# Triangle layers: the tile turned back by transposes ahead of W2, x's transposes beside the probabilities', and the second layer's last scale and bias applied in the convolution

### What does this kernel compute?

```python
# triangle layer, called twice (L0, L2); H = 8 heads of 32 channels, N = 64
scores = einsum('bilhd,bljhd->biljh', q, k) / sqrt(32)
att = softmax(scores, axis=2)
out = einsum('biljh,bilhd,bljhd->bijhd', att, v1, v2)
h = x_in + out.reshape(B, N, N, E) @ Wo
h = layer_norm(h, ln_agg_g, ln_agg_b)             # (h - mean) * rsqrt(var + 1e-5) * g + b
mlp = relu(h @ W1 + b1) @ W2 + b2
return layer_norm(mlp + h, ln_out_g, ln_out_b)
...
# convolution: 3x3 depthwise with the centre tap set to zero, plus x
return conv_general_dilated(x, k * mask, padding='SAME', feature_group_count=256) + x
```

### Which lines change?

Three things change in the triangle layers. The tile hT, which PE adds to the output of W2 by multiplying with the identity, is written first by two transposes, and W2's matmuls are accumulated on it. PE's two transposes of the next pair's x move from between units 8 and 9 to behind unit 10, directly ahead of the transposes of the probabilities. And 1/sqrt(var + eps) starts from exp(-0.5 ln(var + eps)) on ACT in place of a square root on ACT and a reciprocal on DVE, with one table set loaded ahead of the loop that serves both functions. In the second triangle layer the scale and bias of the last norm are left to the convolution, where ACT applies them as it copies the transposed x into the padded image; the store then waits for ACT's normalised tile and not for POOL.

```diff
-def triangle_layer(nc, consts, x, w, out, name):
+def triangle_layer(nc, consts, x, w, out, name, scaled):
...
-                        sp.wait_ge(s["out_ready"], after(m))
+                        sp.wait_ge(s["out_ready"] if scaled else s["on_ready"], after(m))
...
                             pe.wait_ge(s["on_ready"], after(old - 1))
+                            for k in range(KC):
+                                nc.tensor.matmul(psum[:, X, k * P:k * P + P], hT[:, k * P:k * P + P], eye, is_transpose=True,
+                                                 start=(k == 0), stop=False, skip_group_check=True)
                             for f in range(FC):
-                                nc.tensor.matmul(psum[:, X, 0:E], reluT[:, f * P:f * P + P], w2[:, f, :],
-                                                 start=(f == 0), stop=False, skip_group_check=True)
-                            for k in range(KC):
-                                mm = nc.tensor.matmul(psum[:, X, k * P:k * P + P], hT[:, k * P:k * P + P], eye,
-                                                      start=False, stop=(k == KC - 1), skip_group_check=True)
+                                mm = nc.tensor.matmul(psum[:, X, 0:E], reluT[:, f * P:f * P + P], w2[:, f, :],
+                                                      start=False, stop=(f == FC - 1), skip_group_check=True)
                             mm.then_inc(s["w2_mm"], 1)
                         if units:
-                            for u in range(6, 9):
+                            for u in range(6, 11):
                                 unit(n, u)
                         if prep:
                             pe.wait_ge(s["pair_in"], slot_after_each(nxt))
...
                             mm.then_inc(s["pairT_mm"], 1)
-                        if units:
-                            unit(n, 9)
-                            unit(n, 10)
-                        if prep:
                             pe.wait_ge(s["probs_ready"], after(nxt))
...
-                            nc.scalar.activation(root, var_of, ACT.Sqrt, bias=eps).then_inc(s["root"], 1)
+                            nc.scalar.activation(log, var_of, ACT.Ln, bias=eps).then_inc(s["log"], 1)
+                            act.wait_ge(s["log"], after_root(n, 1, 1))
+                            nc.scalar.activation(near, log, ACT.Exp, scale=-0.5).then_inc(s["root"], 1)
...
+                    nc.scalar.preload_act_table_set("natural_log_exp_and_others")
                     pair_steps(act, body)
...
-                            nc.vector.reciprocal(near, root).then_inc(s["rstd"], 1)
-                            dve.wait_ge(s["rstd"], after_root(n, 1))
...
-                        if last:
+                        if last and scaled:
                             pool.wait_ge(s["on_ready"], after(old))
                             nc.gpsimd.tensor_tensor(on, on, out_g[:, :], ALU.mult).then_inc(s["scaled"], 1)
...
-                                                     psum[:, 2 * nxt.slot + k, :].rearrange("p (r c) -> p r c", c=N), ACT.Copy
+                                                     psum[:, 2 * nxt.slot + k, :].rearrange("p (r c) -> p r c", c=N), ACT.Identity,
+                                                     bias=norm_b[:, k:k + 1], scale=norm_g[:, k:k + 1]
```

More of the change, by code:

```diff
@@ L212, in triangle_layer @@
         stats1, stats2 = small[:, 48:54], small[:, 54:60]
-        root, near, rstd, shift = (small[:, 60 + 2 * k:62 + 2 * k] for k in range(4))
+        log, near, rstd, shift = (small[:, 60 + 2 * k:62 + 2 * k] for k in range(4))
         eps = small[:, 70:71]
@@ L229, in triangle_layer @@
                  "o_copy", "wo_mm", "h0_ready", "stats1", "mean1", "stats2",
-                 "mean2", "root", "rstd", "hn_ready", "hT_mm", "hT_copy", "w1_mm",
+                 "mean2", "log", "root", "rstd", "hn_ready", "hT_mm", "hT_copy", "w1_mm",
                  "relu_ready", "w2_mm", "on_ready", "scaled", "out_ready", "out_stored",
@@ L499, in single_steps, with after_root @@
                     straight(n)
-            def after_root(n, nth=5, per=5):
+            def after_root(n, nth=4, per=4):
                 return (n.number + b - 1) * per + nth + CREDIT
@@ L691, in body @@
                         if dense:
-                            act.wait_ge(s["rstd"], after_root(n, 5))
+                            act.wait_ge(s["rstd"], after_root(n, 4))
                             act.wait_ge(s["hT_mm"], after(prv - 1))
@@ L799, in body @@
                             dve.wait_ge(s["root"], after_root(n, 1, 1))
-                            nc.vector.reciprocal(near, root).then_inc(s["rstd"], 1)
+                            nc.vector.scalar_tensor_tensor(tmp1, var_of, EPS_TRI, near, ALU.add, ALU.mult).then_inc(s["rstd"], 1)
                             dve.wait_ge(s["rstd"], after_root(n, 1))
-                            nc.vector.scalar_tensor_tensor(tmp1, var_of, EPS_TRI, near, ALU.add, ALU.mult).then_inc(s["rstd"], 1)
+                            nc.vector.scalar_tensor_tensor(tmp2, tmp1, -0.5, near, ALU.mult, ALU.mult).then_inc(s["rstd"], 1)
                             dve.wait_ge(s["rstd"], after_root(n, 2))
-                            nc.vector.scalar_tensor_tensor(tmp2, tmp1, -0.5, near, ALU.mult, ALU.mult).then_inc(s["rstd"], 1)
-                            dve.wait_ge(s["rstd"], after_root(n, 3))
                             dve.wait_ge(s["hn_ready"], after(prv - 1))
@@ L808, in body @@
                             nc.vector.scalar_tensor_tensor(rstd, tmp2, 1.5, near, ALU.add, ALU.mult).then_inc(s["rstd"], 1)
-                            dve.wait_ge(s["rstd"], after_root(n, 4))
+                            dve.wait_ge(s["rstd"], after_root(n, 3))
                             nc.vector.scalar_tensor_tensor(shift, mean_of, -1.0, rstd, ALU.mult, ALU.mult).then_inc(s["rstd"], 1)
@@ L1405, in global_layer, with conv_layer @@
         clear(nc, [weights_in, wT_mm, wT_copy, b_wide, eps_set, fold_mm, folded, *s.values()])
-def conv_layer(nc, consts, x, taps, out):
+def conv_layer(nc, consts, x, weight, bias, taps, out):
     G = N // 8
@@ L1421, in conv_layer @@
         tap = sb("tap", [P, KC, 9])
+        norm_g, norm_b = sb("weight", [P, KC]), sb("bias", [P, KC])
         image = sb("image", [P, KC, NP * NP])
@@ L1438, in _ @@
                     sp.dma_start(tap[:, k, :], taps.rearrange("a b (k p) -> k p (a b)", p=P)[k], allow_slow_non_contiguous=True).then_inc(s["taps_in"], 16)
-                sp.wait_ge(s["taps_in"], 16 * KC + CREDIT)
+                for dst, src in ((norm_g, weight), (norm_b, bias)):
+                    sp.dma_start(dst[:, :], src.rearrange("(k p) -> p k", p=P), allow_slow_non_contiguous=True).then_inc(s["taps_in"], 16)
+                sp.wait_ge(s["taps_in"], 16 * (KC + 2) + CREDIT)
             @block.gpsimd
@@ L1585, in _ @@
                 sp.wait_ge(consts_in, 16)
-        triangle_layer(nc, consts, x, l0, x1, "tri0")
+        triangle_layer(nc, consts, x, l0, x1, "tri0", True)
         global_layer(nc, consts, x1, l1, xn, q_dram, x2)
-        triangle_layer(nc, consts, x2, l2, x3, "tri2")
-        conv_layer(nc, consts, x3, taps, out)
+        triangle_layer(nc, consts, x2, l2, x3, "tri2", False)
+        conv_layer(nc, consts, x3, l2["ln_out_g"], l2["ln_out_b"], taps, out)
 _TRI = ("Wq", "Wk", "Wv1", "Wv2", "Wo", "ln_agg_g", "ln_agg_b", "W1", "b1", "W2", "b2", "ln_out_g", "ln_out_b")
```

### What does the profiler show before the change?

One profiled execution on the slowest core, in us unless ns is written; L12 is line 12 of the kernel. 1 busy time (PEld: TensorE's weight loads), 2 busy tenths in 40 slices (PEclk: granted clock), 3 DMA queues, 4 the chain that ended last, 5 costly groups with the idle time before them and its releaser, 6 DMA issues. The chain is left out here.

```text
span 4862.7 us, 211919 instructions
## 1 busy us (share of the span) xinstructions
PE 4500.4 (93%) x88240; PEld 3844.9 (79%) x88240; DVE 3415.4 (70%) x5606; ACT 2494.3 (51%) x6334; POOL 2182.3 (45%) x1193
## 2 busy tenths in 40 slices
PE   8899978999958999999699999998899978999966
PEld 7788867888847888888678888887788867788856
DVE  3799954899945666666556666663699953899966
ACT  4577744677624434334343443443577744677733
POOL 0799941999931000000300000000699950999920
PEclk9999989999979999999899999999999989999978
DMA  3000021000021000000300000002000012000012
GB/s 91 19 25 26 25 59 50 23 25 26 24 79 57 13 16 16 13 16 13 98 27 13 16 16 13 16 11 84 25 25 25 25 49 61 23 25 25 25 60 86
DMA packets 189073, 165.80 MB, mean 34 GB/s; under 512 B 26576, under 2 KB 183760, under 8 KB 188880
## 3 DMA queue, kind: packets, MB, share of 16 engines
q1 hardware_dynamic: 188880, 163.09, 11.1%
HBM read 112.69 MB, written 50.33 MB: 34 GB/s over the span
## 5 line engine op out<-in xcount | busy, mean ns | idle before, releaser
L830 POOL TENSOR_TENSOR tri_work<-tri_v,tri_work 128x1024 f32<-128x1024 f32 x768 | 1803.1, 2376 | 69.9 <-PE tri_psum L573 67.5
L749 DVE TENSOR_TENSOR tri_work<-tri_v,tri_psum 128x1024 f32<-128x1024 f32 x1280 | 1505.4, 1217 | 182.1 <-PE tri_psum L573 168.4
L573 PE MATMUL tri_psum<-tri_work 128*32 128x64 f32 x65536 | 1114.6, 222 | 44.5 <-issue 23.9
L573 PEld LDWEIGHTS tri_psum<-tri_work 128*32 128x32 f32 x65536 | 971.4, 110 | 205.1 <-issue 76.0
L1320 ACT ACTIVATE global_work<-global_psum,global_work 128x512 f32<-128x512 f32 x512 | 351.6, 687 | 936.8 <-PE global_psum L1270 936.8
L1289 PE MATMUL global_psum<-global_v_parts,global_pT_high 128*128 128x512 f32 x2048 | 774.1, 413 | 7.7 <-DVE global_pT_low L1381 4.1
L1363 DVE TENSOR_REDUCE global_work<-global_work 128x1 f32<-128x512 f32 x512 | 349.5, 683 | 446.2 <-ACT global_work L1320 446.2
L1402 POOL TENSOR_TENSOR global_work<-global_work,global_bp 128x256 f32<-128x256 f32 x64 | 47.1, 736 | 1327.9 <-DVE global_work L1357 1327.9
L1292 PE MATMUL global_psum<-global_v_parts,global_pT_low 128*128 128x256 f32 x2048 | 574.6, 281 | 0.0
L1289 PEld LDWEIGHTS global_psum<-global_v_parts,global_pT_high 128*128 128x128 f32 x2048 | 385.6, 188 | 102.8 <-DVE global_pT_low L1381 23.3
L1270 PE MATMUL global_psum<-global_k_high,global_q_high 128*128 128x512 f32 x1024 | 422.0, 412 | 12.5 <-DVE global_q_low L1340 12.0
(11 more groups left out here) (155 smaller groups left out, 7116.5 us busy)
## 6 DMA issues: line engine op xcount, KB each, us to landing
tri_work<-in_x SPq DMA_DIRECT2D x192, 128.0 KB, 2.0
tri_work<-x SPq DMA_DIRECT2D x192, 128.0 KB, 2.0
x<-tri_work SPq DMA_DIRECT2D x128, 128.0 KB, 1.7
tri_work<-in_x SPq DMA_DIRECT2D x128, 64.0 KB, 2.2
global_work<-x SPq DMA_DIRECT2D x16, 512.0 KB, 4.5
xn<-global_work SPq DMA_DIRECT2D x16, 512.0 KB, 5.0
qT<-global_work SPq DMA_DIRECT2D x32, 256.0 KB, 2.2
global_work<-qT SPq DMA_DIRECT2D x64, 128.0 KB, 2.2
```

Source lines behind the costliest of these rows:

```text
L573: mm = nc.tensor.matmul(psum[32 * g:32 * g + 32, OW, to:to + N], v1_diag[:, at_diag:at_diag + 32], src[:, at_ * N:at_ * N + N], start=(u = ...
L749: nc.vector.tensor_tensor(prod_d[k % 2].rearrange("p (d j) -> p d j", d=CU), v2[:, c:c + CU, :], psum[:, A[n.slot], head * N:(head + 1) * ...
L830: nc.gpsimd.tensor_tensor(prod_p[k % 2].rearrange("p (d j) -> p d j", d=CU), v2[:, c:c + CU, :], a_sb[n.slot][:, h * N:(h + 1) * N].unsque ...
```

### How fast was the old version?

| what | before |
|---|---|
| time, median of 3 runs | 4855.36 us (4848.96 to 4860.93) |
| the profiled execution's own time | 4864.34 us |
| its span | 4862.7 us |
| granted PE clock in the pair loops (200 to 640, 850 to 1300, 3480 to 3900 us) | 1.00 of full speed |
| 200 to 640 us: PE, DVE, POOL, ACT busy of 440 us | 438.43, 398.34, 429.73, 310.83 us |
| ACT table loads ahead of the square root (line 686) | 120 of 1283 ns |
| POOL, line 843 and line 845, each (pair loop) | 741 and 730 ns |

### What happened to the run time?

About level: a run takes 0.17% more time than it did.

The changed kernel takes 4861.53 us (median of 20 runs, 4850.89 to 4866.88) against 4851.97 us for the kernel before on the same chip (20 runs): a ratio of 1.0017, 95% interval 1.0010 to 1.0023, so 5 to 11 us slower.

The account below looks back on a forecast made before the run. PE and DVE together were taken to bound the pair loop. The terms summed as 4855 + 28 - 11 + 1, about 4872 us; the forecast was 4870 us, with 4822 to 4888 holding 8 times in 10.

Parts of the forecast that it names:

- its highest chance: Whole kernel: slower, given 0.45, against 0.28 for faster and 0.27 for within 0.3%.
- The term mis-sized: Pair loop behind unit 10: x's transposes add 0.20 us and a switch of about 0.03; +28 us over about 120 pairs.
- the ring: Pair loop, 15.8 us a pair: DVE from unit 2 to units 10 and 11, then PE from unit 10 to next unit 0.
- W2's shorter group: Turning back hT on PE: 0.75 us falls to some 0.37, but PE then only waits longer for units 9 and 10.
- POOL's units are not late: Pair loop: removing POOL's two operations, 1.5 us a pair, frees an engine whose units are not late.
- The ends: Four ends of the loops: -11 us from a table load, W2's group and, in the second layer, POOL's 1.5 us.
- The table load of 1.3 us: Ends of the loops: a table load of 1.3 us saved, part of the -11 us.
- W2's 0.8 us: Ends of the loops: twice 0.4 us of W2's group saved, part of the -11 us.
- The convolution: Convolution: its two small loads give about 1 us back.
- The removed table loads: Pair loop: the table loads are on ACT, which waits for others, so what is removed lies beside the ring.

### Why was the prediction right in its direction and by half too large?

The forecast was 4870 us from 4855 (+0.3%), slower because x's transposes come onto the path between DVE's product for unit 10 and PE's unit 11. Measured was +9.6 us between the medians (a ratio of 1.0017), slower for that reason. It lies in the stated range, and within 0.3% of the kernel before, to which the forecast gave 0.27 and not its highest chance.

- **Main cause: x's two transposes, moved behind unit 10, lengthen every steady pair from 15.76 to 15.86 us, some 11 us over the 108 steady intervals (27 of the 31 in each of four loops).** The move alone, on the kernel before, gave a ratio of 1.0035 (1.0022 to 1.0049) and a pair of 15.88 us; the changed kernel without the move gave 1.0003 (0.9994 to 1.0012) and 15.76 us. With the transposes made twice at the new place the pair took 16.09 us and the kernel 4882.87 us (1.0071); twice at the old place 15.76 us and 4849.66 us (0.9997). At the new place all that follows PE's unit 10 is waited for, down to DVE's next unit 2; at the old place, once W2's group is shorter, PE waits 0.12 us for the product of unit 10 anyway, and what is left of the added time there falls into a wait for POOL at unit 14.
- **The term mis-sized: +0.23 us a pair; measured +0.10.** The PE time itself was right: with x's transposes in front, the stretch from there over the probabilities' transposes to unit 11 takes PE 0.81 in place of 0.58 us. But the prediction let DVE set the time from unit 2 to unit 10, and PE start unit 10 when DVE releases it, "ready at about 405.87, and PE begins it about 406.05 already". In fact, from unit 4 on, PE's own list was the longer way to unit 10, by 0.12 us: in the kernel before PE began unit 10 1.40 us after DVE began its product, straight behind unit 9, and with the move alone 1.28 us after, released by DVE. So what stood ahead of unit 9, x's transposes among it, was on the ring too, for its last 0.12 us, and moving them away returns 0.11 to 0.12 of their 0.23 us. The 0.18 us from the product's end to PE's start were read as a hand-over; 0.06 were that, and 0.12 were PE's delay.
- **W2's shorter group gains nothing, as forecast, but not for the reason given.** That it lies beside the ring did not hold: from the group's first weight load to unit 6's it takes 2.10 in place of 2.37 us (0.38 less was forecast), and on the kernel before, the two transposes in place of the identity product alone bring PE's unit 11 forward by 0.10 us. Yet that run gave 0.9997 (0.9988 to 1.0006), and the pair stays at 15.76 us, as units 12 to 15 then take 1.93 in place of 1.83 us. The prediction said that POOL's units are not late. The product for unit 14 ended 0.10 us before PE came to it, and this was no slack: with 0.05 us between them (x's transposes doubled at the old place) PE's last four units took 1.88 us, with none 1.93, and the pair 15.76 us each time. So a second ring, through POOL, is as long as the first. This is read from the times; no run shortened POOL's four products.
- **The ends: -11 us forecast, -9.2 read from the two traces, and the nearness is luck.** The drains, from the last pair's addition after Wo to a loop's last store, became 7.7 us shorter, 6.5 of that in the second layer, where the POOL operations ahead of the store are gone (3.0 were forecast for those). The table load of 1.3 us and W2's 0.8 us forecast for every loop hardly showed: the two drains of the first layer became 1.2 us shorter together, and from POOL's clearing of its buffer to the first addition the four loops took 114.0 us and now 112.5. All this is from one execution each, and a single drain varies by some 2 us.
- **The convolution: +1 us forecast for two loads, +3.4 measured, and not from the loads**: from the first load of the taps to the first load of x it takes 5.5 us with them and without. The copy with a per-partition scale and bias takes 774 ns in place of 595, and each batch entry starts with such copies while DVE waits. With the last norm in the convolution as the only change the kernel was at 1.0002 (0.9993 to 1.0011): the convolution takes back 3.5 of the 6.5 us that the drains give, and the rest is within the noise.
- **The removed table loads** (120 ahead of the square root and 116 back to the exponential, 303 us of ACT, 1283 ns each) and the square root's exchange bring nothing to the steady pair that shows: ACT waited for DVE's statistics before and now waits longer for them (70.2 in place of 42.4 us over 19 pairs). No run made this exchange by itself; with everything but the move the pair was at 15.76 us.

The sum by these terms is +11 - 9.2 + 3.4, about +5 us, at the low end of the measured interval of 5 to 11 us. The ends are the least certain of them: the two profiled executions differ by only 2.0 us (spans of 4862.7 and 4864.7 us) where the medians differ by 9.6.

### What carries over to other kernels?

In a software-pipelined loop that several engines bound together, cost an operation by the stretch of the list that it stands in: 0.2 us more of PE work cost 0.2 us a pair behind unit 10 and nothing ahead of unit 9, where PE had a wait to fill. Do not group like operations to save a switch if the group lands behind the product that PE waits for. And before a saving on one ring is counted, measure the next ring: here a second one of the same 15.76 us took it all, though it had looked 0.10 us early at the unit where they meet.

### What did the runs show of the hardware that was not expected?

An ACT copy of 128x512 from PSUM took 774 ns with per-partition scale and bias (as Identity) and 595 ns without (as Copy). PE's start on a DVE product that it waited for came 1.28 us after DVE's start of it at unit 10, behind other units, and 1.37 us at unit 2 (411.81 to 413.18 us in the changed kernel), behind the matmuls of Wo; DVE is busy for 1.22 us of it, so the hand-over is no fixed figure even within one loop. A POOL product that ended 0.10, 0.05 and 0.00 us before PE came to it left PE's last four units at 1.83, 1.88 and 1.93 us, so about 0.10 us of lead was needed there. Turning back hT by two transposes in place of two float32 identity products cut the weight-load records of it from 0.63 to 0.20 us, yet the whole group with W2 only from 2.37 to 2.10 us.
